# Token shifts of the local layers: from the first normalisation's banks, and by products with moved identities

## What was changed

The first preparation of this network gets a version of its own (`prepare_shifted`): its copies from the banks to `hT` are already one column off, and GpSimd makes the rotation tables in the same phase. The shift phase of depth 0 is dropped; that of depth 1 before the attention stays. Behind each attention, `shifted_norm` takes the place of a shift phase and an affine phase: the upper 64 channels of all even and odd tiles are multiplied by an identity that is moved by one token (`later`), and for odd tiles the last token of the even tile is added by a second product (`carry`); the lower 64 channels are copied; the statistics, the normalisation and the transposes follow in the same phase, and the transposes wait for groups of four tiles. The constants become 256 columns wider.

```diff
@@ -70,7 +70,7 @@
             ("wkr", C), ("wv", C), ("wo", C), ("conv", 3), ("g1_row", C), ("b1_row", C), ("g2_row", C),
             ("b2_row", C), ("router", L3F_EXPERTS), ("causal", QT * S), ("l3f_cos", 2 * S), ("l3f_sin", 2 * S)],
 }
-CW = [("ident", P), ("before", 64), ("above", P), ("full", TILES), ("order", 48), ("home", 2 * TILES)]
+CW = [("ident", P), ("later", P), ("carry", P), ("before", 64), ("above", P), ("full", TILES), ("order", 48), ("home", 2 * TILES)]
 
 
 def most_tiles(experts, keep):
@@ -414,6 +414,10 @@
         for t in range(TILES):
             last = dve.bn_stats(m.stats[:, t, :], src[:, t, :])
         last.then_inc(self.measured, 1)
+        self.settle(dve, m, n, src, dst, eps)
+
+    def settle(self, dve, m, n, src, dst, eps):
+
         dve.wait_ge(self.measured, 2 * n - 1)
         for t in range(TILES):
             last = dve.bn_aggr(m.moments[:, t, :], m.stats[:, t, :])
@@ -1552,37 +1556,46 @@
             turn_pe(pe, m, dst, turned)
 
 
-def shift_phase(nc, m, name, y, w=None, turn_cos=None, turn_sin=None):
+def shifted_views(m):
 
     half = C // 2
+    here = m.hT[half:C, :].rearrange("p (b s) -> p b s", s=S)
+
+    def move(g, copy):
+        bank = m.banks[:, g, :].rearrange("p (b s) -> p b s", s=S)
+        copy(m.hT[0:half, g * 512:(g + 1) * 512], m.banks[0:half, g, :])
+        return copy(here[:, 2 * g:2 * g + 2, 1:S], bank[half:C, :, 0:S - 1])
+
+    return here, move
+
+
+def turning_tables(pool, w, turn_cos, turn_sin):
+
+    h = WIDE // 2
+    for n, (scale, cos, sin) in enumerate(((w["qs_row"], "xq_cos", "xq_sin"), (w["ks_row"], "xk_cos", "xk_sin"))):
+        c = w[cos].rearrange("p (t d) -> p t d", d=WIDE)
+        s = w[sin].rearrange("p (t d) -> p t d", d=WIDE)
+        at = slice(2 * n, 2 * n + 2)
+        pool.tensor_tensor(turn_cos[:, at, :], c, row(scale, QT), ALU.mult)
+        pool.tensor_tensor(turn_sin[:, at, 0:h], s[:, :, 0:h], row(scale[:, h:WIDE], QT), ALU.mult)
+        pool.tensor_tensor(turn_sin[:, at, h:WIDE], s[:, :, h:WIDE], row(scale[:, 0:h], QT), ALU.mult)
+
+
+def shift_phase(nc, m, name, y, w, turn_cos, turn_sin):
+
     with Phase(nc, name) as ph:
         turned, cleared = ph.sem("turned"), ph.sem("cleared")
-        shifted = m.hT[half:C, :].rearrange("p (b s) -> p b s", s=S)
+        shifted, move = shifted_views(m)
 
         @ph.block.gpsimd
         def _(pool):
             pool.memset(shifted[:, :, 0:1], 0.0).then_inc(cleared, 1)
             pool.wait_ge(cleared, 1)
-            if w is not None:
-
-                for n, (scale, cos, sin) in enumerate(((w["qs_row"], "xq_cos", "xq_sin"),
-                                                       (w["ks_row"], "xk_cos", "xk_sin"))):
-                    c = w[cos].rearrange("p (t d) -> p t d", d=WIDE)
-                    s = w[sin].rearrange("p (t d) -> p t d", d=WIDE)
-                    at = slice(2 * n, 2 * n + 2)
-                    h = WIDE // 2
-                    pool.tensor_tensor(turn_cos[:, at, :], c, row(scale, QT), ALU.mult)
-                    pool.tensor_tensor(turn_sin[:, at, 0:h], s[:, :, 0:h], row(scale[:, h:WIDE], QT), ALU.mult)
-                    pool.tensor_tensor(turn_sin[:, at, h:WIDE], s[:, :, h:WIDE], row(scale[:, 0:h], QT), ALU.mult)
+            turning_tables(pool, w, turn_cos, turn_sin)
 
         @ph.block.tensor
         def _(pe):
             turn_pe(pe, m, y, turned)
-
-        def move(g, copy):
-            bank = m.banks[:, g, :].rearrange("p (b s) -> p b s", s=S)
-            copy(m.hT[0:half, g * 512:(g + 1) * 512], m.banks[0:half, g, :])
-            copy(shifted[:, 2 * g:2 * g + 2, 1:S], bank[half:C, :, 0:S - 1])
 
         @ph.block.scalar
         def _(act):
@@ -1595,6 +1608,97 @@
             for g in (1, 3):
                 dve.wait_ge(turned, g + 1)
                 move(g, lambda dst, src: dve.tensor_copy(dst, src))
+
+
+def prepare_shifted(nc, m, w, turn_cos, turn_sin):
+
+    with Phase(nc, "L0f_prepare") as ph:
+        norm = Normalization(ph)
+        turned, cleared = ph.sem("turned"), ph.sem("cleared")
+        shifted, move = shifted_views(m)
+
+        @ph.block.gpsimd
+        def _(pool):
+            pool.memset(shifted[:, :, 0:1], 0.0).then_inc(cleared, 1)
+            pool.wait_ge(cleared, 1)
+            turning_tables(pool, w, turn_cos, turn_sin)
+
+        @ph.block.vector
+        def _(dve):
+            norm.dve(dve, m, 1, m.x, m.xn, 1e-5)
+            for n, g in ((3, 1), (4, 3)):
+                dve.wait_ge(turned, n)
+                move(g, lambda dst, src: dve.tensor_copy(dst, src))
+
+        @ph.block.scalar
+        def _(act):
+            norm.act(act, m, 1, m.x, m.xn)
+            for n, g in ((1, 0), (2, 2)):
+                act.wait_ge(turned, n)
+                move(g, lambda dst, src: act.activation(dst, src, ACT.Copy))
+
+        @ph.block.tensor
+        def _(pe):
+            for g in (0, 2, 1, 3):
+                pe.wait_ge(norm.low if g < 2 else norm.high, g % 2 + 1)
+                for t in range(4):
+                    last = pe.transpose(m.banks[:, g, t * P:(t + 1) * P], m.xn[:, 4 * g + t, :], m.k["ident"])
+                last.then_inc(turned, 1)
+
+
+def shifted_norm(nc, m, name, columns):
+
+    half = C // 2
+    with Phase(nc, name) as ph:
+        norm = Normalization(ph)
+        moved, first_half, even_half, odd_half, turned = (ph.sem(n) for n in (
+            "moved", "first_half", "even_half", "odd_half", "turned"))
+        order = (0, 2, 1, 3)
+        pairs = lambda ap: ap.rearrange("p (b two) c -> p b two c", two=QT)
+        old, new = pairs(m.xn[:, :, :]), pairs(m.o[:, :, :])
+        rows = lambda n: m.banks[:, n, :].rearrange("p (b c) -> p b c", c=half)
+
+        @ph.block.tensor
+        def _(pe):
+            pe.matmul(rows(0), m.k["later"], old[:, :, 0, half:C], start=True, stop=True).then_inc(moved, 1)
+            pe.matmul(rows(1), m.k["later"], old[:, :, 1, half:C], start=True, stop=False)
+            pe.matmul(rows(1), m.k["carry"], old[:, :, 0, half:C], start=False, stop=True).then_inc(moved, 1)
+            pe.wait_ge(even_half, 1)
+            pe.wait_ge(odd_half, 1)
+            for g in order:
+                pe.wait_ge(norm.low if g < 2 else norm.high, g % 2 + 1)
+                for t in range(4):
+                    last = pe.transpose(m.banks[:, g, t * P:(t + 1) * P], m.o[:, 4 * g + t, :], m.k["ident"])
+                last.then_inc(turned, 1)
+
+        @ph.block.scalar
+        def _(act):
+            act.activation(m.o[:, :, 0:half], m.xn[:, :, 0:half], ACT.Copy).then_inc(first_half, 1)
+            act.wait_ge(moved, 2)
+            act.activation(new[:, :, 1, half:C], rows(1), ACT.Copy).then_inc(odd_half, 1)
+            norm.act(act, m, 1, m.o, m.o)
+            for n, g in ((1, 0), (2, 2)):
+                act.wait_ge(turned, n)
+                act.activation(m.hT[:, g * 512:(g + 1) * 512], m.banks[:, g, :], ACT.Identity, scale=columns[0],
+                               bias=columns[1])
+
+        @ph.block.vector
+        def _(dve):
+            dve.wait_ge(moved, 1)
+            dve.tensor_copy(new[:, :, 0, half:C], rows(0)).then_inc(even_half, 1)
+            dve.wait_ge(even_half, 1)
+            dve.wait_ge(first_half, 1)
+            for t in range(0, TILES, QT):
+                dve.bn_stats(m.stats[:, t, :], m.o[:, t, :])
+            dve.wait_ge(odd_half, 1)
+            for t in range(1, TILES, QT):
+                last = dve.bn_stats(m.stats[:, t, :], m.o[:, t, :])
+            last.then_inc(norm.measured, 1)
+            norm.settle(dve, m, 1, m.o, m.o, 1e-5)
+            for n, g in ((3, 1), (4, 3)):
+                dve.wait_ge(turned, n)
+                dve.tensor_scalar(m.hT[:, g * 512:(g + 1) * 512], m.banks[:, g, :], columns[0], columns[1],
+                                  ALU.mult, ALU.add)
 
 
 class Bands:
@@ -1922,22 +2026,27 @@
 def l0_ffn(nc, m, w, fetch, blanks):
     free = max(width(XW["L0x"]), width(XW["L1x"]))
     turn = m.xw[:, free:free + 8 * WIDE].rearrange("p (s n d) -> p s n d", s=2, d=WIDE)
+
+    def at_depth(d):
+        wd = {n[:-1]: v for n, v in w.items() if n.endswith(str(d))}
+        wd.update({n: w[n] for n in ("band", "xq_cos", "xq_sin", "xk_cos", "xk_sin")})
+        return wd
+
     with ExitStack() as held:
         m.hold_wide(nc, held, "V0")
-        prepare(nc, m, "L0f")
+        prepare_shifted(nc, m, at_depth(0), turn[:, 0], turn[:, 1])
     for d in range(2):
-        wd = {n[:-1]: v for n, v in w.items() if n.endswith(str(d))}
-        wd.update({n: w[n] for n in ("band", "xq_cos", "xq_sin", "xk_cos", "xk_sin")})
-        with ExitStack() as held:
-            m.hold_wide(nc, held, f"V{2 * d + 1}")
-            shift_phase(nc, m, f"L0f{d}_shift", m.xn, wd, turn[:, 0], turn[:, 1])
+        wd = at_depth(d)
+        if d > 0:
+            with ExitStack() as held:
+                m.hold_wide(nc, held, "V1")
```

(6 more changed lines are left out.)

## The program it belongs to

```python
def shift_token(t):
    t1, t2 = jnp.split(t, 2, axis=-1)
    t2 = jnp.pad(t2, ((0, 0), (1, 0), (0, 0)))[:, :-1]
    return jnp.concatenate([t1, t2], axis=-1)

def _layer(x, wqkv, qs, ksc, wo, lg, lb, w1, b1, w2, b2):
    b, n, _ = x.shape
    h = shift_token(x)
    qkv = h @ wqkv
    ...
    x = x + o @ wo
    h = shift_token(x)
    mu = h.mean(-1, keepdims=True)
    var = h.var(-1, keepdims=True)
    h = (h - mu) / jnp.sqrt(var + 1e-05) * lg + lb
    h = h @ w1 + b1
    a, g = jnp.split(h, 2, axis=-1)
    h = a * jax.nn.gelu(g, approximate=False)
    x = x + h @ w2 + b2
    return x
...
x = x + _L0_ffn_ref(_layernorm(x, axis=-1), ...)
```

## The kernel as it stood

| what | value |
|---|---|
| time, median of 3 runs | 2636.2 us (2625.6 to 2642.3) |
| the profiled execution, its own time | 2634.28 us |
| the profiled execution, its span | 2632.4 us |
| mean granted TensorE clock | 0.872 of full speed |
| TensorE matmuls busy | 2032.3 us, 77% |
| VectorE busy | 1511.9 us, 57% |
| ScalarE busy | 1217.9 us, 46% |
| GpSimd busy | 1113.7 us, 42% |
| DMA in the first fortieth of the span | 143 GB/s |

### Profiler output for the unedited kernel

How to read it: one execution, slowest core, us unless ns; L and a number is a source line. 1 busy time by engine, 2 the same in 40 slices (tenths; PEclk the granted TensorE clock), 3 DMA queues, 4 the chain that set the end, 5 groups by cost and what they waited for, 6 DMA issues and landing times. The chain is left out here.

```text
span 2632.4 us, 41990 instructions
## 1 busy us (share of the span) xinstructions
PE 2032.3 (77%) x14361; PEld 1262.8 (48%) x14361; DVE 1511.9 (57%) x3598; ACT 1217.9 (46%) x2857; POOL 1113.7 (42%) x1094
## 2 busy tenths in 40 slices
PE   3892579757874888769689859499999999559737
PEld 1442257525652223347467635256666666435425
DVE  5667786468755777534465434455555555567533
ACT  1562377336752467523234313266666666414412
POOL 2320696058811333143210044176767676335222
PEclk7896799878987799879789769699999999869958
DMA  5630000030001433012110012300000000034102
GB/s 143 86 42 0 7 1 1 1 97 1 2 1 20 111 46 47 2 48 55 55 55 1 1 66 67 114 1 1 1 1 1 1 1 1 1 37 51 15 26 61
DMA packets 80029, 83.65 MB, mean 32 GB/s; under 512 B 13985, under 2 KB 75169, under 8 KB 78913
## 3 DMA queue, kind: packets, MB, share of 16 engines
q1 hardware_dynamic: 67568, 59.76, 11.6%
q0 software_dynamic: 10528, 20.44, 2.3%
q10 hardware_dynamic: 1728, 0.79, 0.3%
HBM read 42.33 MB, written 19.05 MB: 23 GB/s over the span
## 5 line engine op out<-in xcount | busy, mean ns | idle before, releaser
L2307 POOL TENSOR_SCALAR L3x_prob<-L3x_prob,L3x_inverse 128x512 f32<-128x512 f32 x256 | 395.6, 1563 | 170.1 <-DVE L3x_inverse L2468 170.1
L2391 ACT ACTIVATE L3x_prob<-L3x_prob,L3x_row_top 128x512 f32<-128x512 f32 x256 | 181.9, 711 | 77.5 <-DVE L3x_row_top L2443 77.5
L2443 DVE CUSTOM_DVE_ANT_0 L3x_prob<-L3x_pS,L3x_mask_now 128x512 f32<-128x512 f32 x256 | 161.6, 687 | 84.4 <-PE L3x_pS L2315 84.4
L922 DVE TENSOR_REDUCE L1x_row_top<-L1x_pS 128x2 f32<-128x1024 f32 x128 | 155.0, 1222 | 57.6 <-PE L1x_pS L737 57.0
L866 ACT ACTIVATE L1x_prob_by_key<-L1x_pX 128x512 f32<-128x512 f32 x256 | 146.0, 597 | 85.6 <-PE L1x_pX L744 82.1
L2328 PEld LDWEIGHTS L3x_pT<-const,L3x_prob 128*128 128x128 f32 x1024 | 114.6, 141 | 51.4 <-issue 48.3
L2328 PE MATMUL L3x_pT<-const,L3x_prob 128*128 128x128 f32 x1024 | 134.9, 275 | 2.2 <-ACT L3x_probT L2398 2.2
L1805 ACT ACTIVATE L0f_prob<-L0f_prob,L0f_row_top 128x128 f32<-128x128 f32 (+1 forms) x256 | 106.5, 417 | 63.7 <-DVE L0f_row_top L1868 63.6
L2315 PE MATMUL L3x_pS<-L3x_kT,L3x_qT 64*128 64x512 f32 x512 | 128.3, 620 | 0.0
L2361 PE MATMUL L3x_pO<-L3x_probT,L3x_v 128*64 128x256 f32 x1024 | 124.6, 385 | 1.7 <-ACT L3x_probT L2398 1.7
L2450 DVE COPY L3x_probT<-L3x_pT 128x512 f32<-128x512 f32 x128 | 88.5, 691 | 60.3 <-PE L3x_pT L2328 60.0
(11 more groups left out here) (520 smaller groups left out, 5294.5 us busy)
## 6 DMA issues: line engine op xcount, KB each, us to landing
L0x_key_stack<-xw SPq DMA_DIRECT2D x48, 128.0 KB
L1x_key_stack<-xw SPq DMA_DIRECT2D x96, 64.0 KB
L3f_stacks<-L3f_qk_part SPq DMA_DIRECT2D x96, 64.0 KB
fw<-in_f_L3f SPq DMA_DIRECT2D x1, 4483.5 KB, 13.5
fw<-in_f_L1f POOLq DMA_DIRECT2D x1, 4359.0 KB
fw<-in_f_L0f POOLq DMA_DIRECT2D x1, 3890.0 KB
fw<-in_f_L2f SPq DMA_DIRECT2D x1, 3460.0 KB, 11.1
L0x_query_stack<-xw SPq DMA_DIRECT2D x42, 64.0 KB
```

What stands on the lines that cost most here:

```text
L922: dve.tensor_reduce(m.top[:, g % 3, at:at + 2], m.pS[:, j % 2, :].rearrange("p (t k) -> p t k", k=SK), AX_X, ALU.max, negate=True).then_in ...
L2307: pool.tensor_scalar(prob(u, h, t), prob(u, h, t), m.inverse[:, u % 2, h, t:t + 1], None, ALU.mult).then_inc(a.normed, 1)
L2391: act.activation(prob(u, h, t), prob(u, h, t), ACT.Exp, scale=-1.0, bias=m.top[:, u % 2, h, t:t + 1], accum_out=m.total[:, u % 2, h, t:t + ...
L2443: dve.tensor_tensor_reduce(prob(u, h, t), m.pS[:, 2 * t + h, :], m.mask_now[:, b % 2, :], -1.0, 3.0e38, ALU.add, ALU.min, accum_out=m.top[ ...
```

## A guess before measuring

Three stages fenced by barriers, serial chains of one engine after another, were taken to set the time; savings of 7.5 + 6 + 4.4 + 3.3 - 1 = 20.2 us (0.77%) gave 2616 us, range 2601 to 2632.

## Measured

Run time went down by 0.51%.

The changed kernel took 2621.3 us (median of 7 runs, 2614.2 to 2628.2) against 2636.2 us before: ratio 0.9949, 95% interval 0.9925 to 0.9973, some 13 us by the ratio. That lies within the forecast range of 2601 to 2632 us. The profiled execution spans 2626.4 us (2632.4 before).

A forecast was written before the change was run, and what follows sets the result against it.

The forecast's parts named there:

- The stages are chains fenced by barriers: Three touched stages: each a serial chain of one engine after another, so what is cut should come off the time.
- Three products with moved identities: Normalisations of depth 0 and 1: 12.5 us to the end of statistics becomes about 5, saving 7.5 and some 6 us.
- my 0.5 us: Normalisation: estimate for each 512-column product, from sixteen products of 128 columns in 1.94 us.
- The clock: Normalisation of depth 0: long products priced at the clock where sixteen products of 128 columns took 1.94 us.
- Transposes by groups of tiles: End of both normalisation stages: first scaled tile to last bank falls from 7.7 to 5.5 us, saving 2.2 us twice.
- Shifted copies in the first preparation: First preparation: the shift behind it is dropped, four half copies replace two whole ones (1.35 us more); 3.3 us saved.
- 128 KB more to load: First load: wider constants cost about 1 us at 143 GB/s.
- The strongest way to be slower: Gated layer behind the norm: TensorE at 1.2 GHz throughout would lose 32 us, giving 2648 us.

## Looking back

### Why the prediction was right

The kernel became faster by 0.5% in a first set of runs (ratio 0.9949, interval 0.9925 to 0.9973) and by 0.7% in a second (0.9927, 0.9903 to 0.9951); forecast were 20 us, 0.77%, 2616 us. **The main cause is the shorter chain behind the two attentions:** the stage that shifted, turned back, normalised and turned again took 23.0 and 21.2 us, and the new one takes 15.6 and 13.7 us in a first trace of the changed kernel, 13.8 and 13.65 us in a second. With these two stages alone in the kernel and the first preparation as before, it was already faster by some 10 us (ratio 0.9961, interval 0.9945 to 0.9976). The old stage was seen six times in three traces (21.2 to 23.0 us, mean 22.3), the new one six times in three others (13.65 to 15.6 us, mean 14.3): 16.0 us for the two depths, where 17.9 were forecast.

- **The stages are chains fenced by barriers, so that a cut comes off.** Inside the stages this held: the first trace lost 18.1 us there, the second 19.8 us. The kernel's time fell by some 13 and 19 us in the two sets. For a small cut it did not hold: with the new first preparation alone its stage was 3.3 us shorter, as forecast, and the kernel some 6 us slower (ratio 1.0023, interval 1.0006 to 1.0039). The trace of that kernel has the difference in stages with unchanged instructions, which were up to 5 us longer or shorter than before; why they were longer on average over twelve runs is open.
- **Three products with moved identities in place of a shift, a barrier, 16 transposes back and four bank copies: about 5 us to the end of the statistics, saving 7.5 us at depth 0 and 6 us at depth 1.** The replacement took 5.1 us where it met the higher clock (2.4 GHz) and 6.8 us where it met the lower (1.2 GHz); the savings were 5.7 and 5.4 us in the first trace, 7.4 and 5.4 us in the second. The term of the sum that was mis-sized is the product: 0.86 us and 1.70 us instead of my 0.5 us, which I had taken from 16 transposes of 128 columns in 1.94 us. An fp32 product of 512 columns is two instructions in the trace, 0.43 us each at the higher clock; 0.86 us x 2.4 GHz is 2064 cycles, four per column, while the transposes took 2.3 by the same reckoning. The Trainium skill, page "FP8 and Floating Point Precision", section "TensorE Precision Notes", says that true fp32 takes four passes through the array; the trace agrees, with 4.03 cycles per column. That the 5 us came out all the same at the higher clock is luck: the sum gave the products 1.2 us (three of 0.5 us would be 1.5), and of three products of 0.86 us only the first lies ahead of VectorE's work, 1.13 us from its start to the eviction. The second and third ran while VectorE evicted and measured the even half, and the odd half was ready just before VectorE took it up (747.80 and 747.83 us). With the third product left out the stage stayed at 13.8 us.
- **The clock.** I compared a stretch of depth 0 that had partly run at the lower clock (its transposes back took 3.65 us, at depth 1 1.94 us) with a replacement priced at the higher. In the first trace the replacement also fell to the lower clock there, and VectorE waited 1.26 us for the odd half. In the second it did not, and 5.1 us were reached at depth 0 too. The Trainium skill, page "TensorE: Matmul & The Clock Gate", section "What's actually happening", names the two states, 1.2 GHz as the default and 2.4 GHz once there is activity; the two spacings of the products, 0.85 and 0.43 us per instruction, agree.
- **Transposes by groups of tiles: 2.2 us per stage.** Right: from the first scaled tile to the last bank it was 7.7 us and became 5.75 us at depth 0, 7.9 and 5.75 us at depth 1. Making the transposes wait for all tiles again lengthened both ends by 2.2 us.
- **Shifted copies in the first preparation: 3.3 us.** Right, 3.27 us: 10.80 to 7.53 us from the first scaled tile to the attention.
- **128 KB more to load, 1 us.** Too large: the next stage began 0.14 us later (15.76 to 15.90 us; 0.14 to 0.47 us in all seven traces with the wider constants), and the wider constants alone showed no cost at the end (ratio 1.0009, interval 0.9995 to 1.0024).
- **The strongest way to be slower, the gated layer behind the normalisation at the lower clock, 32 us.** It did not happen in the changed kernel's traces: that stage with the shift behind it is 38.8 us both before (501.55 to 540.30) and after (490.40 to 529.17, and again in the second trace). It did happen in part in three variants: there the stage began at the lower clock and took 40.5 to 42.6 us, at a granted clock of 0.96 to 0.89 instead of 1.00. So the danger was real, but cost 1.7 to 3.8 us and not 32, since the clock rose again within the stage.
- **What ate into the first trace.** Stages of unchanged instructions moved by some 5 us elsewhere too. The first trace of the changed kernel is only 6.0 us shorter though its three stages lost 18.1 us: of the 13.7 us that untouched stages lost behind them, the causal attention had 5.9 us (207.8 us at a granted clock of 0.85 before, 213.7 us at 0.83 after) and the wide cross attention 3.8 us (603.5 to 607.3 us), with TensorE busy 4.9 and 4.1 us longer on the same instructions. In the second trace the causal attention was longer still (215.7 us at 0.82), the wide cross attention as before (603.2 us).

What stays open is whether the causal attention is longer as a rule in the changed code (212.6 to 215.7 us in six traces with any part of the new code, 207.8 us in the two without), or whether six executions chanced on it. The wider constants by themselves do not bring it about each time, since one of the two short ones has them. Over all runs of a set the changed code's mean granted clock was not lower (0.877 and 0.879 against 0.875 and 0.876).

### What to carry to other kernels

Between barriers, price a rewritten stage from its own chain, and price an fp32 product by rows of an fp32 product, not of a transpose: for 512 columns that is 0.86 us here and not 0.49. Count only the products that stand ahead of the engine that sets the stage. Let transposes follow the tiles group by group when the tiles come from two engines; it was worth 2.2 us in a stage of 16 tiles. Read a gain of a few us in the stage itself: single stages of this kernel move by 4 to 8 us from execution to execution with the same instructions, and a 3 us cut did not show in the kernel's time.

### What the runs showed of the hardware that was not expected

- The same instructions between the same barriers have lengths some 4 to 8 us apart. In part they go with the granted clock: the causal attention took 207.8 us at 0.85 and 213.7 us at 0.83, the gated layer with the shift behind it 38.8 us at 1.00 and 42.5 us at 0.89. In part they do not: one attention took 210.0 us and 215.0 us, both at 0.90, with VectorE's busy time at 153.1 and 155.0 us. Runs of one kernel spread over 17 us (2624.6 to 2641.1 us for the kernel before in the two sets that the experiments were compared with).
- Three products of 512 columns drop to the lower clock in the middle in some executions and not in others: 1.70 us for a product that took 0.86 us at the next depth. The stage grew from 13.7 to 15.6 us.
